# A graph network on one core: GpSimd waits for the landing of its last gather at every second block

### What does this kernel compute?

```python
def _L0_gnn_ref(N, W1, w2, src, dst):                 # "pool"
    e = (jnp.tanh(N @ W1.T) @ w2)[src]
    ex = jnp.exp(e - segment_max(e, dst)[dst])
    a = ex / segment_sum(ex, dst)[dst]
    return segment_sum(a[:, None] * N[src], dst)

def transformer_conv(x, ...):                         # "multi" (8 heads), "single" (1 head)
    key_e = k[src] + e                                # e = edge_attr @ We
    alpha = sum(q[dst] * key_e, -1) / sqrt(C)
    p = exp(alpha - segment_max(alpha, dst)[dst])
    w = p / (segment_sum(p, dst)[dst] + 1e-16)
    return segment_sum((v[src] + e) * w, dst) + (x @ Ws + bs)

h = jnp.maximum(_layernorm(x), 0.0)
x = x + _L0_gnn_ref(h, W1, w2, src, dst)
h = jnp.maximum(_layernorm(x), 0.0)
x = x + L1(h)      # transformer_conv with 8 heads, relu, transformer_conv with one head
```

### What was edited?

Ahead of every block with an even number from 2 on, GpSimd waits for the semaphore of the last gather of the block before, and then goes on as it did.

```diff
@@ dense_stage, block.gpsimd
             def landed_row(n, j):
                 pool.wait_ge(gathered[n % 2][j], gathered_base[n % 2] + (n // 2 + 1) * 16)
 ...
             for n in range(BLOCKS):
                 u = n % R
+                if n % 2 == 0 and n >= 1:
+                    landed_row(n - 1, J - 1)
                 if n >= R:
                     pool.wait_ge(E["rows"].sem, items_done + E["rows"].base)
                     settle(g, pool)
```

### Where does the old version spend its time?

One profiled execution on the slowest core, in us unless ns is written; L12 is line 12 of the kernel. 1 busy time (PEld: TensorE's weight loads), 2 busy tenths in 40 slices (PEclk: granted clock), 3 DMA queues, 4 the chain that ended last, 5 costly groups with the idle time before them and its releaser, 6 DMA issues. The chain is left out here.

```text
span 7118.7 us, 177491 instructions
## 1 busy us (share of the span) xinstructions
PE 5838.5 (82%) x40779; PEld 4567.9 (64%) x40779; DVE 4495.9 (63%) x12423; ACT 3477.9 (49%) x8557; POOL 4785.6 (67%) x4738
## 2 busy tenths in 40 slices
PE   3788888889766677777778788877888999999997
PEld 2677777778764366666677777774555555666666
DVE  4344445555566677788889999995444555555554
ACT  2334444444444455556666666663334444444442
POOL 0677777777773277777777777752777777777760
PEclk7678888888987788888888888887999999999999
DMA  2455556656543566667676777655445555555552
GB/s 79 123 139 145 149 151 158 163 161 166 139 91 85 179 182 185 187 197 196 195 199 202 202 204 203 197 170 147 108 109 111 116 117 118 123 122 121 123 118 63
DMA packets 1085570, 1056.98 MB, mean 148 GB/s; under 512 B 398825, under 2 KB 857245, under 8 KB 1084533
## 3 DMA queue, kind: packets, MB, share of 16 engines
q1 hardware_dynamic: 909364, 633.73, 33.1%
q0 software_dynamic: 175168, 411.90, 23.7%
HBM read 885.97 MB, written 159.07 MB: 147 GB/s over the span
## 5 line engine op out<-in xcount | busy, mean ns | idle before, releaser
L752 POOL DMA_INDIRECT ring_multi<-kv_rows,src_cols x1564 | 1783.1, 1140 | 593.4 <-issue 472.2
L1134 POOL DMA_INDIRECT ring_pool<-pool_rows,src_cols x1564 | 1480.7, 947 | 659.2 <-issue 466.2
L1134 POOL DMA_INDIRECT ring_single<-h_rows,src_cols x1564 | 1480.5, 947 | 563.2 <-issue 461.0
L1297 ACT ACTIVATE row_single<-ring_single 128x512 f32 x488 | 308.3, 632 | 1152.3 <-POOLq L1125 682.6
L1297 ACT ACTIVATE row_pool<-ring_pool 128x520 f32 x488 | 309.2, 634 | 1138.2 <-POOLq L1125 1114.7
L837 DVE TENSOR_TENSOR kv<-ring_multi,term_multi 128x1024 f32<-128x1024 f32 x488 | 598.1, 1226 | 325.3 <-POOLq L743 221.5
L924 PE MATMUL ps_p_multi<-message_multi,onehot 128*128 128x136 f32 x3904 | 707.2, 339 | 1.1 <-issue 1.1
L1214 DVE CUSTOM_DVE_ANT_0 masked_single<-mask_single,ps_s_single,start_single 128x512 f32<-128x512 bf16 x488 | 364.3, 747 | 500.1 <-PE ps_s_single L1245 444.0
L924 PEld LDWEIGHTS ps_p_multi<-message_multi,onehot 128*128 128x128 f32 x3904 | 657.1, 246 | 1.4 <-issue 1.4
L1263 PE MATMUL ps_p_pool<-row_pool,probT_pool 128*128 128x129 f32 x3904 | 623.4, 312 | 0.7 <-DVE probT_pool L1227 0.7
L1270 PE MATMUL ps_t_pool<-ident,prob_pool 128*128 128x128 f32 x1952 | 360.2, 315 | 321.1 <-ACT prob_pool L1311 320.3
(11 more groups left out here) (224 smaller groups left out, 12339.3 us busy)
## 6 DMA issues: line engine op xcount, KB each, us to landing
term_multi<-edge_terms SPq DMA_DIRECT2D x488, 256.0 KB
edge_terms<-edge_term SPq DMA_DIRECT2D x391, 256.0 KB
dst_pool<-in_dst_rows SPq DMA_DIRECT2D x488, 128.0 KB
dst_multi<-in_dst_rows SPq DMA_DIRECT2D x488, 128.0 KB
dst_single<-in_dst_rows SPq DMA_DIRECT2D x488, 128.0 KB
query_multi<-query_parts SPq DMA_DIRECT2D x488, 96.0 KB
cols<-query_cols SPq DMA_DIRECT2D x488, 64.0 KB
ring_pool<-pool_rows,src_cols POOLq DMA_INDIRECT x1564
```

Source lines behind the costliest of these rows:

```text
L752: pool.indirect_dma_start(out=ring[:, u, j, :], out_offset=None, in_=rows, in_offset=bass.IndirectOffsetOnAxis(ap=g.src_cols[:, c:c + 1], ...
L1134: pool.indirect_dma_start(out=ring[:, u, j, :], out_offset=None, in_=rows, in_offset=bass.IndirectOffsetOnAxis(ap=g.src_cols[:, c:c + 1], ...
L1297: S_.activation(row[:, (u + ahead) % U, :, 0:copied], in_ring(items, u, -ahead, 0, copied), ACT.Copy)\
```

### How fast was the old version?

| what | value |
|---|---|
| median of three runs | 7119.59 us (7115.7 to 7119.6) |
| profiled execution, its own time | 7120.47 us |
| profiled execution, span | 7118.7 us |
| busy PE, DVE, ACT, POOL | 5838.5, 4495.9, 3477.9, 4785.6 us |
| gathers ring_pool, ring_single (L1134) | 1564 each, 947 ns of one |
| gathers ring_multi (L752) | 1564, 1140 ns of one |

### What was predicted before the run?

GpSimd's gathers were taken to bound pooling and, with the waits, the whole single head. 7120 + 546 (pooling) + 475 (single head) = 8141 us, put at 8150 us for possibly longer landings in busier queues; range 8010 to 8280 us.

### Faster or slower?

The kernel now needs 13.7% more time.

The kernel with the change takes 8089.58 us (median of 8 runs, 8062.68 to 8108.89), the kernel before 7113.84 us (8 runs, 7101.19 to 7119.6). The ratio is 1.1367, with a 95% interval of 1.1347 to 1.1386: 976 us slower. The profiled execution with the change has a span of 8083.8 us, 965 us more than the one before.

The account below looks back on a forecast made before the run.

Parts of the forecast that it names:

- GpSimd bounds pooling, and would bound the single head to its end: Both stages: GpSimd's gathers set the pace; with the wait a single-head block goes from 5.1 to 6.5 us on GpSimd.
- TensorE was to need 5.9 us: Late single head: TensorE's estimated time a block, from 1.5 items a block at 3.9 us an item.
- A landing read from the two ends of pooling: First and last block of pooling: a gather lands about 3.8 us after its start, with some 0.2 us to set off again.
- The price of a wait: At each of 195 added waits a stage: about 2.8 us of GpSimd's time, as 3.8 + 0.2 - 1.25.
- +546 us for pooling: Pooling: all of the added waiting is on the path, 195 x 2.8 us.
- The 70 us that the ring's lead would take up in the single head: Single head: some 70 of 546 us are taken up by the stretch in which TensorE now trails the gathers.
- 475 was forecast: Single head: the net growth of the stage, +475 us, left of 546 us after some 70 us are taken up.
- The other side: At the added waits: landing is mostly over when the wait is reached, kernel stays at 7120 us; chance within 0.2% 0.02.

### Why was the prediction right, and which of its terms were off?

The main cause: in pooling and the single head GpSimd's issue of gathers sets the pace, one each 1.25 us, and the added wait leaves GpSimd idle until the gather that it has just issued has landed (3.06 and 3.39 us after its start), and for a steady 0.80 and 0.85 us more before the next one starts. At the 195 waits of a stage the time from one gather's start to the next rises from 1.26 to 3.85 us in pooling and from 1.31 to 4.23 us in the single head. That gave +481 and +530 us on the stretches from first to last gather, and with 35 us won back behind the last gather and 11 us elsewhere the span grew by 965 us; the median went from 7113.84 to 8089.58 us. Forecast were 8150 us, and 8010 to 8280 as the range. The mechanism was right, and two of its terms were off in ways that cancel.

- **That GpSimd bounds pooling, and would bound the single head to its end.** It held. With four plain fills of a spare tile in place of each wait, which put 2.2 us between two gathers, the kernel took 7877.4 us: of 858 us of added GpSimd work 776 us showed. With the change GpSimd needs 6.3 to 6.4 us a block through all of pooling and 6.5 to 6.6 us through all of the single head, its last quarter included, where TensorE was to need 5.9 us. ScalarE's copies in the single head wait 1459.5 us for the announcement, and only 174.6 us for TensorE; in the 650 us up to its last gather it is 309.1 and 77.8 us, where before it was 29.5 and 304.3 us. The margin there is small: TensorE is busy 593.5 of the last 642 us of the single head's gathers, at a granted clock of 0.93 where it was 1.00.
- **A landing read from the two ends of pooling: 3.8 us from a gather's start, and 0.2 us to go on, a gap of 4.0 us.** The sum is close to the mean of the two stages (3.85 and 4.23 us), but by luck, as neither part is right. The landing takes 3.06 us in pooling and 3.39 us in the single head, and going on takes 0.80 and 0.85 us, four times what was put in. The 3.8 us were the time to ScalarE's copy, and the copy starts only behind the announcement: in the trace before, the semaphores of those two gathers are full 3.44 and 3.49 us after the start, and the copies come 0.4 us later. With landings of 3.2 us and the 0.2 us kept, the same sum would have come to about 7900 us, below the range. That one landing at each end of one stage stood for 390 was a weak place too.
- **The price of a wait, 4.0 - 1.25 = 2.8 us.** Gross, it was 2.6 us in pooling and 2.9 us in the single head. The sum left out a term: before, GpSimd already lost time at the announcements, waiting for gathers that landed late, and a part of that went away (the gap there fell from 1.36 to 1.29 us, some 25 to 30 us a stage). Net, a wait cost 481 / 195 = 2.47 us and 530 / 195 = 2.72 us. So +546 us for pooling was 65 us too much. Of the 2.6 us gross in pooling, 0.8 us is the going on.
- **The 70 us that the ring's lead would take up in the single head.** Measured by the time from the last gather to the end of the span, it was 168.2 - 133.5 = 35 us; and the stage's net was 530 - 35 = 495 us where 475 was forecast. This error and the one before go opposite ways.
- **The other side, that the ring of eight blocks hides the waits.** It doesn't: the ring evens out when blocks come and not how many come in a time. ScalarE waited for announcements before the change already (1114.7 us in pooling), so the ring held no stock to live on. When the wait stood ahead of every block, each wait of pooling cost 2.45 us, as with half as many of them, and the kernel took 9034.8 us.

Four other explanations were tried and fell. A wait at this place has no price if its gather has already landed: with the wait on the first gather of the block, issued 5.0 us earlier, the kernel took 7119.7 us, a ratio of 1.0008 (0.9995 to 1.0022). It isn't that the queue of gathers has run empty: with the wait on the third gather, and the fourth still under way, it took 7631.7 us, and a wait in pooling cost 1.31 us for 2.60, about one gather's 1.25 us less. It isn't that the consumers hear of the block late: with the block announced at the wait it took 8150.7 us, no gain and a loss of 61 us. It isn't, for the most part, a fixed price of halting and starting again: with four fills and the wait behind them it took 8106.6 us, 17 us more than with the wait alone, as the fills run while the gather lands.

TensorE's mean granted clock fell from 0.875 to 0.821, and its busy time rose from 5838.5 to 6340.9 us for the same 40779 matmuls. This comes with the slower supply and isn't what makes it slower. What runs behind the ring can hold the gathers up only through the wait for a free slot, and that is 0.3 and 1.8 us with the change (16.8 and 33.8 us before). The growth sits at the added waits: 195 x 2.60 = 506 us in pooling, of which 25 us went away again at the announcements.

The bar of a gather in the profile ends before its data has moved. GpSimd's bar is 0.94 us long, and with the wait it goes on 3.4 to 4.9 us after the gather's start (the tenth and the ninetieth percentile of the waits of both stages). The Trainium skill, in "Perfetto Trace Analysis", section "DMA Instruction — SWDGE (GPSIMD)", says that the reported end is the end of descriptor generation and not of the data's movement. The trace agrees: in pooling the data has landed 3.06 us after the start of a bar of 0.94 us. The Trainium skill, in "DMA: Bandwidth & Descriptors", section "Latency and other measured facts", gives a fixed cost of about 2 us for a DMA. An estimate from it, with the bar of 0.94 us, is 2.9 us from start to landing. The landings measured here, 3.06 and 3.39 us, are 0.1 and 0.5 us longer, and the measurement decides. The 0.80 and 0.85 us to the next gather come on top.

### What carries over to other kernels?

Where one engine only issues transfers and its issue sets the pace, a wait on the newest transfer costs the landing time (here 3.1 to 3.4 us) and the time to go on (here 0.8 us), less whatever is issued behind it; name a transfer at least one landing older (here four gathers, 5.0 us) and the same wait is free. Buffers downstream don't repay it, since they spread supply and add none. If such a wait can't be avoided, put work of the same engine ahead of it: 2.3 us of fills ran under the landing for some 0.05 us. When a landing is read from the first user of its data, take off what stands between the two: here 0.4 us of announcement and of the user's own start.

### What did the runs show of the hardware beyond that?

- When GpSimd waits for a landing, its next gather starts a steady 0.80 us (pooling) or 0.85 us (single head) after the last increment of the semaphore, with half the waits, with all of them, and with the wait on the third gather alike (0.80 to 0.81 and 0.85 us).
- A landing is neither the same in both stages nor steady: from start to start the gap at the wait has a median of 3.62 us and a ninetieth percentile of 4.78 in pooling, and 4.25 and 5.04 in the single head, with gathers of nearly the same size (520 and 512 bytes a row). With twice as many waits the single head's mean fell to 3.92 us. The traces point to the transfers that SyncE issues. Between 0.5 and 2.0 us after the start of a gather waited for in pooling, these held 10% of the DMA engines' time where it landed within 2.8 us, and 38% where it took over 3.4 us. In the single head it was 23 and 28% with the change, and 5 and 32% with the wait ahead of every block. No run varied that load, so the cause is not shown.
- Dependent fills on GpSimd run almost back to back: four of 128x500, each waiting for the one before through a semaphore, took 0.53 us each with 0.06 us between them.
- Telling the consumers while the issuing engine stands idle costs it time, 0.20 us between the landing and the next gather, that is hidden when the same instructions stand behind a gather just issued.
